# Statistics of the first layer moved into its convolution loop, sample by sample, on ScalarE; one accumulator bank for the depthwise taps instead of two

## The diff under test

Layer 0's statistics stage is emptied. Sample 0's moments are made at the start of the convolution stage, and those of sample b + 1 in the steps in which sample b is convolved, in 21 numbered steps (`statistics_at`). ScalarE makes them with accumulating activations (sum, and sum of squares) over eight parts of 1024 elements per partition, loaded again through two buffers, and copies the edge columns; TensorE, VectorE and ScalarE each do their share of the small chain at given steps of the loop. One PSUM bank is needed for the small results, so the depthwise accumulation has one bank: ScalarE copies a tile out before it starts the next one in the same bank, and its order in a step changes. VectorE adds the final result (`fin`) one tap earlier. The ring of `c_x0e` goes from 8 tiles to 6. Memsets and constants are as before, but in this stage.

```diff
--- before.py
+++ after.py
@@
 def layer0_statistics(nc, t):
...
-            with dve.Fori(0, B) as b:
...
+    pass
...
+STEPS = 21
+
+
+def statistics_at(g):
+
+
+    return [(b, g + 23 - 16 * b) for b in range(B) if 0 <= g + 23 - 16 * b < STEPS]
...
-    RING = 8
+    RING = 6
+    PARTS = 8
+    PART = H // 2 * W // PARTS
+    COUNT = H // 2 * W
...
+        XC = sb("c_xc", [P, 2, PART])
+        SQ = sb("c_sq", [P, 2, PARTS])
+        EC = sb("c_ec", [P, 2, H // 2])
...
-        pY = [ctx.enter_context(nc.psum_tensor(f"c_py{s}", [P, SL * W], F32)) for s in range(2)]
+        pY = ctx.enter_context(nc.psum_tensor("c_py", [P, SL * W], F32))
+        pS = ctx.enter_context(nc.psum_tensor("c_ps", [P, 16], F32))
...
+            def part(b, q):
+                n = PARTS * b + q
+                wait(sp, part_used, n - 1)
+                for h in range(2):
+                    sp.dma_start(XC[C * h:C * h + C, n % 2, :], halves[b, h, :, q * PART:(q + 1) * PART])\
+                        .then_inc(part_in[n % 2], 16)
...
+            part(0, 0)
+            part(0, 1)
+            for dst, src in ((ER[LO, :, :], t.x[:, :, 0, :].rearrange("b c w -> c b w")),
+                             (ER[UP, :, :], t.x[:, :, H - 1, :].rearrange("b c w -> c b w")),
+                             (taps, t.w0taps), (grp[:, :], t.grp), (band[:, :], t.band), (cnt[:, :], t.cnt),
+                             (half[:, :], t.half), (b12[:, :], t.b12), (b3[:, :], t.b3)):
+                sp.dma_start(dst, src).then_inc(st_const_in, 16)
+            for q in range(2, PARTS):
+                part(0, q)
...
+                for b, j in statistics_at(at_stage["step"]):
+                    if j < PARTS:
+                        part(b, j)
...
+            def part(b, q):
+                n = PARTS * b + q
+                x = XC[:, n % 2, :]
+                act.wait_ge(part_in[n % 2], 32 * (n // 2) + 32)
+                step(act.activation(EC[:, :, 8 * q:8 * q + 8], x.rearrange("p (r w) -> p w r", w=W)[:, 0:W:W - 1, :], ACT.Copy))
+                step(act.activation(x, x, ACT.Copy, accum_out=SQ[:, 0, q:q + 1]))
+                act.activation(x, x, ACT.Square, accum_out=SQ[:, 1, q:q + 1]).then_inc(part_used, 1)
+
+            def moments(b):
+                act.wait_ge(part_used, PARTS * b + PARTS)
+                for k in range(2):
+                    act.activation(SQ[:, k, :], SQ[:, k, :], ACT.Copy, scale=1.0 / COUNT, accum_out=EX[:, k:k + 1])
+                for k in range(2):
+                    ins = act.activation(EC[:, k, :], EC[:, k, :], ACT.Copy, scale=-1.0, accum_out=NE[:, k:k + 1])
+                ins.then_inc(moments_done, 1)
+
+            def deviation(b):
+                act.wait_ge(group_done, b + 1)
+                step(act.activation(MV[:, :], pS[:, 0:2], ACT.Copy))
+                step(act.activation(NM[:, :], MV[:, 0:1], ACT.Copy, scale=-1.0))
+                step(act.activation(VR[:, 0:1], MV[:, 0:1], ACT.Identity, scale=NM[:, :], bias=MV[:, 1:2]))
+                step(act.activation(VR[:, 1:2], VR[:, 0:1], ACT.Identity, bias=fixed[:, 0:1]))
+                act.activation(STD[:, :], VR[:, 1:2], ACT.Sqrt).then_inc(std_done, 1)
+
+            def scales(b):
+                scale, shift, scale1, shift1 = [t.gn0[:, k, b:b + 1] for k in range(4)]
+                act.wait_ge(inverse_done, b + 1)
+                step(act.activation(NW[:, 0:1], RS[:, :], ACT.Copy, scale=RS[:, :]))
+                step(act.activation(NW[:, 1:2], NW[:, 0:1], ACT.Copy, scale=VR[:, 1:2]))
+                step(act.activation(NW[:, 2:3], NW[:, 1:2], ACT.Identity, scale=-0.5, bias=fixed[:, 1:2]))
+                step(act.activation(scale, RS[:, :], ACT.Copy, scale=NW[:, 2:3]))
+                step(act.activation(shift, NM[:, :], ACT.Copy, scale=scale))
+                act.activation(scale1, scale, ACT.Identity, bias=fixed[:, 2:3])
+                act.activation(shift1, shift, ACT.Identity, bias=b12[:, 1:2])
+                step(act.activation(D[:, 1:2], EX[:, 0:1], ACT.Copy, scale=float(COUNT)))
+                act.activation(D[:, 0:1], D[:, 1:2], ACT.Identity, bias=NE[:, 1:2])
+                act.activation(D[:, 2:3], D[:, 1:2], ACT.Identity, bias=NE[:, 0:1]).then_inc(scales_done, 1)
+
+            def statistics(b, j):
+                if 1 <= j <= PARTS:
+                    part(b, j - 1)
+                if j == 9:
+                    moments(b)
+                if j == 11:
+                    deviation(b)
+                if j == 13:
+                    scales(b)
+                if j == 16:
+                    act.wait_ge(mean_done, b + 1)
+                    act.activation(XM[:, :], pS[LO, 2:3], ACT.Identity, scale=1.0 / (H * W), bias=b0[LO, :])\
+                        .then_inc(xm_done, 1)
+                if j == 18:
+                    act.wait_ge(across_done, b + 1)
+                    step(act.activation(X2[:, 0:1], pS[:, 3:4], ACT.Identity, bias=b12[:, 2:3]))
+                    act.activation(X2[:, 1:2], X2[:, 0:1], ACT.Identity, bias=b12[:, 0:1]).then_inc(x2_out, 1)
...
+            for dst, src in ((w0blk, t.w0blk), (wfblk, t.wfblk), (w3, t.w3blk)):
+                act.dma_start(dst, src).then_inc(weights_in, 16)
+            for j in range(16):
+                if j == 6:
+                    act.wait_ge(weights_in, 48)
+                    for w, parts in ((w0blk, t.w0), (wfblk, t.wf)):
+                        act.activation(parts[0][:, :, :], w, ACT.Copy).then_inc(weights_hi, 1)
+                if j == 9:
+                    act.wait_ge(st_const_in, 9 * 16)
+                    act.wait_ge(cleared, 1)
+                statistics(0, j)
...
-                if d := at_stage["dw"]:
-
-                    act.wait_ge(x0_odd[d.s], 32 * d.half + 32)
-                    wait(act, y_done, d.n - 1)
-                    act.activation(rows(pY[d.s][:, :]), X0O[:, at(d), 0:W], ACT.Copy, scale=w1[:, 0:1])\
-                        .then_inc(y0_done, 1)
...
-                    act.activation(Y[:, y.s, :], pY[y.s][:, :], ACT.Copy).then_inc(y_done, 1)
+                    act.activation(Y[:, y.s, :], pY[:, :], ACT.Copy).then_inc(y_done, 1)
+                if d := at_stage["dw"]:
+                    act.wait_ge(x0_odd[d.s], 32 * d.half + 32)
+                    wait(act, y_done, d.n)
+                    act.activation(rows(pY[:, :]), X0O[:, at(d), 0:W], ACT.Copy, scale=w1[:, 0:1])\
+                        .then_inc(y0_done, 1)
                 if x := at_stage["norm"]:
                     act.wait_ge(xt_in[x.s], 32 * x.half + 32)
+                    act.wait_ge(scales_done, x.b + 1)
...
+                for b, j in statistics_at(at_stage["step"]):
+                    statistics(b, j)
...
+            def statistics(b, j):
+                if j == 10:
+                    pe.wait_ge(moments_done, b + 1)
+                    pe.matmul(pS[:, 0:2], grp[:, :], EX[:, :], start=True, stop=True).then_inc(group_done, 1)
+                if j == 15:
+                    pe.wait_ge(v_done, b + 1)
+                    for k in range(TAPS):
+                        last = pe.matmul(pS[LO, 2:3], taps[:, k, :], V[:, k:k + 1], start=(k == 0), stop=(k == TAPS - 1))
+                    last.then_inc(mean_done, 1)
+                if j == 17:
+                    pe.wait_ge(xm_done, b + 1)
+                    pe.matmul(pS[:, 3:4], band[:, :], XM[:, :], start=True, stop=True).then_inc(across_done, 1)
+                if j == 19:
+                    pe.wait_ge(x2_out, b + 1)
+                    for k in range(TAPS):
+                        last = pe.matmul(pS[:, 4 + k:5 + k], w3[:, k, :], X2[:, 1:2], start=True, stop=True)
+                    last.then_inc(b3_done, 1)
+
+            pe.wait_ge(st_const_in, 9 * 16)
+            for j in range(16):
+                statistics(0, j)
+            pe.wait_ge(weights_lo, 2)
...
+                    if j == 0:
+                        for b, done in statistics_at(at_stage["step"]):
+                            statistics(b, done)
...
+            def statistics(b, j):
+                if j == 12:
+                    dve.wait_ge(std_done, b + 1)
+                    dve.reciprocal(RS[:, :], STD[:, :]).then_inc(inverse_done, 1)
+                if j == 14:
+                    scale, shift = t.gn0[:, 0, b:b + 1], t.gn0[:, 1, b:b + 1]
+                    dve.wait_ge(scales_done, b + 1)
+                    dve.tensor_copy(V2[:, 3:6], D[:, :])
+                    dve.scalar_tensor_tensor(V2[:, 0:3], RX[:, :, b], half[:, 1:2], D[:, :], ALU.mult, ALU.add)
+                    dve.scalar_tensor_tensor(V2[:, 6:9], RX[:, :, b], half[:, 0:1], D[:, :], ALU.mult, ALU.add)\
+                        .then_inc(v_chain, 1)
+                    dve.wait_ge(v_chain, 2 * b + 1)
+                    dve.tensor_scalar(V[:, :], V2[:, :], scale, None, ALU.mult).then_inc(v_chain, 1)
+                    dve.wait_ge(v_chain, 2 * b + 2)
```

(150 more changed lines are left out.)

## What the kernel has to compute

```python
def _gn(v, G=32, eps=1e-5):          # statistics over 2 channels and all pixels of a sample
    ...
    return ((g - m) / jnp.sqrt(s + eps)).reshape(v.shape)

def _L0_conv_ref(x, w0, b0, w1, b1, w2, b2, w3, b3, wf, bf):
    x0 = conv2d(x, w0, b0, pad=1)
    x1 = conv2d(x0, w1, b1, pad=1, groups=c)          # depthwise 3x3
    m = jnp.mean(x0, axis=(2, 3))
    x2 = conv_over_channels(m, w2) + b2
    out = x1 + x2[:, 0, :, None, None]
    fil = jnp.einsum('oc,bchw->bohw', w3[:, :, 0, 0], out) + b3[None, :, None, None]
    out = jnp.sum(unfold3x3(x0) * fil.reshape(b, c, K * K, h, w), axis=2)
    out = jnp.where(out >= 0, out, 0.2 * out)
    return conv2d(out, wf, bf, pad=1) + pre

x = x + _L0_conv_ref(_gn(x), ...)
```

## The kernel as it stood

| | before |
|---|---|
| median of three runs | 3602.59 us |
| the profiled execution: its own time | 3596.89 us |
| its span | 3595.1 us |
| busy: PE, DVE, POOL, ACT | 3060.3, 2774.5, 2349.9, 1434.7 us |
| mean DMA rate | 143 GB/s |

### Its profile

The page is one execution under the profiler, slowest core; times in us unless marked ns, Lnnn a source line. Parts: engine busy times, 40 slices in busy tenths (PEclk is TensorE's granted clock), DMA queues, the critical chain, the costliest instruction groups (busy, mean ns, idle before and its releaser), DMA issues. The chain is left out here.

```text
span 3595.1 us, 65113 instructions
## 1 busy us (share of the span) xinstructions
PE 3060.3 (85%) x24280; PEld 1915.2 (53%) x24280; DVE 2774.5 (77%) x4589; ACT 1434.7 (40%) x2348; POOL 2349.9 (65%) x1288
## 2 busy tenths in 40 slices
PE   0079999999999999999998676678655999999997
PEld 0045555555555555555554575566544555555553
DVE  4559999999999999999999574677653666666661
ACT  0034444434444444444442220677304455445442
POOL 0049999999999999999998100445223566565563
PEclk9999999999999999999999887899777999999998
DMA  9824544454545454445543669653842577677658
GB/s 219 180 72 114 124 116 121 120 124 118 125 113 128 114 126 118 122 117 123 122 117 92 221 223 185 195 159 129 154 103 91 126 187 175 170 183 178 169 139 198
DMA packets 620725, 512.96 MB, mean 143 GB/s; under 512 B 108752, under 2 KB 520208, under 8 KB 615568
## 3 DMA queue, kind: packets, MB, share of 16 engines
q1 hardware_dynamic: 570208, 471.54, 54.2%
q10 hardware_dynamic: 50224, 37.50, 3.6%
HBM read 258.28 MB, written 71.30 MB: 92 GB/s over the span
## 5 line engine op out<-in xcount | busy, mean ns | idle before, releaser
L403 POOL TENSOR_TENSOR c_pr<-c_pr 128x1024 f32<-128x1024 f32 x384 | 955.7, 2489 | 49.3 <-DVE c_pr L586 13.3
L524 PE MATMUL c_p<-c_y,w_hi 64*64 64x512 f32 x1024 | 522.3, 610 | 28.5 <-DVE c_pr L586 17.6
L527 PE MATMUL c_p<-c_ys,w_hi 64*64 64x512 f32 x1024 | 522.5, 610 | 0.0
L526 PE MATMUL c_p<-c_ys,w_hi 64*64 64x512 f32 x1024 | 522.5, 610 | 0.0
L525 PE MATMUL c_p<-c_y,w_hi 64*64 64x512 f32 x1024 | 522.5, 610 | 0.0
L586 DVE SCALAR_TENSOR_TENSOR c_pr<-c_p,b3p,c_x0o 128x512 f32<-128x512 f32 x640 | 465.2, 744 | 56.8 <-POOL c_pr L403 35.2
L595 DVE SCALAR_TENSOR_TENSOR c_py<-c_x0o,c_w,c_py 128x512 f32<-128x512 f32 x640 | 476.9, 745 | 28.0 <-ACT c_py L449 27.8
L1789 PE MATMUL s_pc<-s_gw,s_b 128*128 128x512 f32 x960 | 431.3, 600 | 10.7 <-DMA s_gw<-s_g 8.4
L1287 POOL TENSOR_TENSOR r_out<-r_x,r_out 128x1024 f32<-128x1024 f32 x64 | 153.9, 2404 | 416.2 <-DVE r_out L1356 416.2
L499 PE MATMUL c_pf<-c_th,wf_hi 128*128 128x512 f32 x768 | 358.0, 466 | 7.3 <-DVE c_out L606 6.4
L499 PE MATMUL c_p<-c_xh,w_hi 128*128 128x512 f32 x768 | 332.8, 433 | 16.1 <-POOL c_xl L429 12.6
(11 more groups left out here) (222 smaller groups left out, 6934.3 us busy)
## 6 DMA issues: line engine op xcount, KB each, us to landing
s_gw<-s_g SPq DMA_DIRECT2D x160, 272.0 KB, 5.3
c_x<-in_x_rows_dram SPq DMA_DIRECT2D x256, 160.0 KB, 3.4
c_x0o<-c_x0e SPq DMA_DIRECT2D x256, 130.0 KB, 3.2
st_x<-in_x_dram SPq DMA_DIRECT2D x64, 512.0 KB, 15.8
c_ys<-c_y SPq DMA_DIRECT2D x256, 128.0 KB, 2.9
c_to<-c_te SPq DMA_DIRECT2D x256, 128.0 KB, 2.5
c_xr<-in_x_dram SPq DMA_DIRECT2D x256, 128.0 KB, 3.0
x<-c_out SPq DMA_DIRECT2D x256, 128.0 KB, 2.5
```

The lines of the kernel that those rows point to most:

```text
L403: pool.tensor_tensor(PR[:, 2 * k:2 * k + 2, :], PR[:, 2 * k - 2:2 * k, :], PR[:, 2 * k:2 * k + 2, :], ALU.add).then_inc(add_done, 1)
L524: pe.matmul(a[LO, :], w3[LO, k, LO], Y[LO, m.s, :], **both)
L526: pe.matmul(a[UP, :], w3[LO, k, LO], YS[LO, m.s, :], **both)
L527: pe.matmul(b[LO, :], w3[UP, k + 1, UP], YS[UP, m.s, :], **both).then_inc(w3_done, 2)
```

## Measured

Change in run time: -2.2%.

The kernel went from 3602.60 to 3523.47 us (medians; 3519.57 to 3527.52 over four runs), a ratio of 0.9782 with a 95% interval of 0.9765 to 0.9799: 79.1 us faster. The profiled execution took 3525.79 us, its span is 3524.0 us.

| landmark in the trace | before, us | after, us | earlier by |
|---|---|---|---|
| first convolution matmul | 201.93 | 56.14 | 145.8 |
| first final addition (`c_out`) | 299.42 | 166.10 | 133.3 |
| last final addition | 2010.16 | 1932.44 | 77.7 |
| end of the span | 3595.1 | 3524.0 | 71.1 |

The account below looks back on a forecast made before the run. The prediction took the convolution to be bound by PE, VectorE and GpSimd, nearly full together; 3602.6 us less 137 at the start plus 30 given back in the loop made about 3495 us, range 3460 to 3540.

Parts of the forecast that it names:

- the start: Ahead of the first convolution matmul: only sample 0's statistics stay, so it comes near 65 us, 137 us earlier.
- the loads and the passes: Before the first matmul: about 15 us of loads and constants, then 36 us for sample 0's eight parts.
- The chain and the first normalisation: Behind sample 0's eight parts: with these two, the first matmul should come near 65 us.
- the single bank: Full loop: copy and first tap between two VectorE taps should just be covered by VectorE's other work; 5 us charged.
- VectorE's small instructions: Full loop: about seven a sample at 0.24 us, 1.5 us, on a full VectorE; 10 us charged over seven samples.
- TensorE's small matmuls: Full loop: two groups a sample, about 4 us; 7 us charged over seven samples for the part not hidden.
- The danger named for the other side: Convolution loop: the bank's 1.27 us shows in all 128 steps, 163 us, ending near 3654 us; chance of slower 0.04.
- ScalarE's passes: Inside the loop: ScalarE does some 30 us more per sample, into its idle half, which should hide.
- The filling steps: Seven steps where the pipeline fills: ScalarE is now longer there; 8 us charged.

## Afterwards

### Why the prediction was right about the direction and too high about the gain

The measured 3523.5 us lies in the range of 3460 to 3540, but 28 us above the 3495 that the sum gave. That it is no further off is partly luck: the start gained 9 us more than was forecast, which hides part of what the loop lost.

The gain came from the start, as was said: with sample 0's statistics alone ahead of it, the first convolution matmul moved from 201.93 to 56.14 us, by 146 us where 137 had been estimated. The 9 us lie in the loads and the passes: the first part was on ScalarE at 8.5 us, where 15 had been taken, and the eight parts took 32.4 us, where 36 had; 1 us of closing steps went against it. The chain and the first normalisation behind them took 14 us, as estimated.

**The main cause of the missing gain is the full loop, which gave back 55.6 us, where 22 had been charged for VectorE, TensorE and the single bank.** Two terms of the sum were mis-sized, and one was not in it.

VectorE's small instructions were charged 10 us, at 0.24 us each as their like took before the loop. That is the step that failed most. In the loop, two of the five that make the input of the first small matmuls last 1.0 to 2.4 us in each sample: they take their data from SBUF alone, and they end when GpSimd's running 2.4 us addition ends. The step they stand in takes 17.1 us instead of 13.8, which is 23 us in seven samples. With the same five instructions on PSUM operands, none lasted over 0.24 us beside a busy GpSimd, the loop was 24.6 us shorter and the kernel took 3494.4 us, 29 less. A duration read where GpSimd was idle did not hold where it is busy over 90% of the time. The Trainium skill states the mechanism, in "SBUF — State Buffer", section "Who interferes with whom": a VectorE instruction with two SBUF inputs contends with a GpSimd instruction that reads SBUF; a copy or tensor_scalar in a mode that uses both ports contends with GpSimd too; and an instruction with at most one SBUF input outside those modes does not. By that rule the two-input instruction waits, and so does the tensor_scalar if it runs in such a mode, and their PSUM forms do not. The trace agrees: for sample 2 they took 2.42 and 2.35 us in SBUF against 0.21 and 0.23 with PSUM operands. That the copy and the tensor_scalar run in such a mode, no trace here shows.

The stall also has an aftermath that was not in the sum. For sample 2, TensorE idles 2.15 and 1.45 us behind it and then runs for 3.5 us at a granted clock of 0.52. The clock falls in five of the seven samples, and the next step takes 16.1 to 16.8 us there; in the two others it stays at 1.00, and the step takes 14.6 us. I estimate 8 us in all from the difference of 1.6. With PSUM operands, and so without the stall, the clock stays at 1.00 there in all seven samples, and this step falls from 15.79 to 14.91 us on average with its matmuls unchanged.

TensorE's small matmuls were charged 7 us, "the part that does not hide". Little of them hides: with eight of nine left out in both groups the kernel took 3508.7 us, 15 less, and the loop was 18.6 us shorter, where the groups last 1.21 and 2.06 us, 23 us in seven samples. The step of the second group went from 15.79 to 13.75 us on average. The trace shows why: for sample 2, from the first filter of that step (494.51 us) to that of the next (509.87 us) TensorE waits for nothing, and less the group's 2.06 us this is 13.30 us of work in a step of 13.76. Half a microsecond of room takes no group of two. In three samples the step is 15.4 to 15.6 us, as this room gives; in the four others it is 16.0 to 16.1, as TensorE there also waits some 0.45 us for VectorE. Moved to the end of the step, the groups cost the same (3527.0 us).

The groups themselves had been read at 2.09 and 4.01 us in the kernel before and called slower-clocked there. The granted clock reads 1.00 in both places, so the difference to 1.21 and 2.06 us in the loop is not explained by it; the 4 us a sample that were put in for both are near the 3.3 us measured.

The single bank was charged 5 us and cost nothing that the trace shows: steps without small work of VectorE or TensorE last 13.75 to 13.79 us as before, and ahead of the depthwise taps that read `c_x0o` VectorE waited 12.9 us for ScalarE in the whole kernel, against 27.8 us before. The danger named for the other side, 1.27 us in each of 128 steps, did not come: in one step of the kernel after, the copy and the first tap run on ScalarE from 438.49 to 439.87 us, while VectorE does two multiplications of the main product and the final addition that was moved up, and VectorE's next tap starts at 440.28 us without a wait. ScalarE's passes hide in the full loop, as was forecast: with both the SBUF operands and most of the small matmuls removed and all passes kept, the loop is 1718.0 us against 1710.7 before.

The filling steps were charged 8 us and gave back 12.5. Of these, 7.2 us stand between the first convolution matmul and the first filter (29.8 us before, 36.95 after). There ScalarE becomes the chain: its drains of x0 follow each other about every 7.0 us instead of 5.4. Before, it waited some 2 us for TensorE in most of these steps; from 75 to 89 us it now waits for nothing. In the timeline of ScalarE after, one such step runs from one drain of x0 to the next, with the pass of sample 1 in it:

```profile
82.48 0.67 ACT L426 ACTIVATE c_x0e<-c_p,c_b 128x512 f32<-128x512 f32 x1
83.05 0.22 ACT L321 ACTIVATE c_ec<-c_xc 128x16 f32<-128x16 f32 x1
83.30 1.06 ACT L322 ACTIVATE c_xc<-c_xc 128x1024 f32<-128x1024 f32 x1
84.26 0.18 ACT L322 ACTIVATION_READ_ACCUMULATOR c_xc<-c_xc 128x1 f32 x1
84.48 1.06 ACT L323 ACTIVATE c_xc<-c_xc 128x1024 f32<-128x1024 f32 x1
85.44 0.19 ACT L323 ACTIVATION_READ_ACCUMULATOR c_xc<-c_xc 128x1 f32 x1
...
89.46 0.67 ACT L426 ACTIVATE c_x0e<-c_p,c_b 128x512 f32<-128x512 f32 x1
```

The other 5.3 us stand between the first filter and the first final addition. In that stretch TensorE is busy 61.0 us instead of 57.9, at a mean granted clock of 0.88 instead of 0.95, as the busy times show (length, then PE, PEld, DVE, ACT, POOL, granted clock, DMA share, GB/s; first the kernel before, then the kernel after):

```profile
231.73:299.42 67.69, 57.87 (x300) 28.90 (x301) 64.19 (x95) 26.21 (x43) 57.30 (x31) 0.95 0.39 96
```

```profile
93.09:166.10 73.01, 61.00 (x297) 30.13 (x298) 63.43 (x92) 32.74 (x64) 57.82 (x32) 0.88 0.39 93
```

Both parts are read from the traces; no run took the passes out of the filling, and why the clock is lower there stays open.

### What to carry to other kernels

Price a small instruction by the place it goes to, not by the place it comes from: beside a GpSimd that is nearly always busy, a VectorE instruction on a few elements in SBUF cost up to a whole GpSimd addition (2.4 us), and operands in PSUM took that away (29 us here for 35 instructions). On an engine with half a microsecond of room per step, a group of two microseconds shows nearly in full, at both places in the step that were tried; spreading it over steps was not tried. Work moved to an engine that is really half idle, as ScalarE's passes here, was nearly free in the full pipeline and cost where the pipeline fills.

### What the runs showed that was not expected

VectorE looked full before (1549 of 1600 us), yet with PSUM operands and one of nine small matmuls the five small instructions of a sample hardly lengthen their step (14.10 us on average, and 13.8 in four samples of seven). Their 0.9 us come out of room that VectorE has in a step. In samples 1, 3 and 7 this room is an idle wait behind the five instructions: it is 1.0 to 1.2 us in the step before theirs and 0.3 us or less in their own, as here for sample 3 in the timeline of this kernel.

```profile
636.29 0.75 DVE L592 SCALAR_TENSOR_TENSOR c_pr<-c_p,b3p,c_x0o 128x512 f32<-128x512 f32 x1 [1.11 <-PE c_p L495]
...
650.08 0.75 DVE L592 SCALAR_TENSOR_TENSOR c_pr<-c_p,b3p,c_x0o 128x512 f32<-128x512 f32 x1 [0.28 <-PE c_p L495]
```

In other steps the room seems to go into the duration of another instruction, the leaky ReLU (`c_te`, both inputs in SBUF). In the three samples whose step grew, to 14.3 to 14.6 us, it lasts 1.8 to 2.1 us just ahead of the five instructions, and 0.9 to 1.0 us in the next step, as here for sample 2 in the same kernel:

```profile
421.58 1.78 DVE L606 SCALAR_TENSOR_TENSOR c_te<-c_ac 128x512 f32<-128x512 f32 x1
424.60 0.15 DVE L551 COPY c_ps<-c_ps 128x3 f32<-128x3 f32 x1
...
435.92 0.96 DVE L606 SCALAR_TENSOR_TENSOR c_te<-c_ac 128x512 f32<-128x512 f32 x1
```

In the changed kernel the same instruction took 0.68 us at one time and 2.07 us at another:

```profile
427.20 0.68 DVE L603 SCALAR_TENSOR_TENSOR c_te<-c_ac 128x512 f32<-128x512 f32 x1
...
461.04 2.07 DVE L603 SCALAR_TENSOR_TENSOR c_te<-c_ac 128x512 f32<-128x512 f32 x1
```

In the full loop of the kernel before it lasted between 0.68 and 2.1 us as well. That these durations hold a wait for GpSimd is read from their likeness to the small instructions; no run gave this instruction a PSUM operand. If so, the wait is counted as busy time: a VectorE that is 97% busy had up to 1.4 us of room in a step of 13.76, while a TensorE with gaps too small to see had 0.46.
